# Projections of later batches from scaled fp16 parts in a transformer layer kernel

**Profiler page.** The page is one execution under the profiler, slowest core; times in us unless marked ns, Lnnn a source line. Parts: engine busy times, 40 slices in busy tenths (PEclk is TensorE's granted clock), DMA queues, the critical chain, the costliest instruction groups (busy, mean ns, idle before and its releaser), DMA issues.

```text
span 1886.2 us, 45836 instructions
## 1 busy us (share of the span) xinstructions
PE 1797.6 (95%) x19137; PEld 953.8 (51%) x19137; DVE 1402.3 (74%) x4347; ACT 837.4 (44%) x984; POOL 358.4 (19%) x358
## 2 busy tenths in 40 slices
PE   6799999999999999999999999999999999999898
PEld 3344655445554545545455455454555445554454
DVE  6876698857988489865897759986698856988234
ACT  1556322763247522564315742277322763237521
POOL 5213020222112220112201212022120231112100
PEclk8699999999999999999999999999999999999999
DMA  8421440224302433205232063121540214401000
GB/s 234 99 60 34 126 101 13 70 51 118 92 24 59 102 90 79 62 11 139 56 76 70 3 157 76 38 70 24 136 101 13 70 40 119 101 13 48 2 1 23
DMA packets 63150, 132.06 MB, mean 70 GB/s; under 512 B 10912, under 2 KB 30112, under 8 KB 56992
## 3 DMA queue, kind: packets, MB, share of 16 engines
q1 hardware_dynamic: 62944, 129.13, 27.2%
HBM read 69.60 MB, written 57.15 MB: 67 GB/s over the span
## 4 chain that ended last, share of the span: by engine, by line
PE 71%; DVE 11%; issue 6%; ACT 5%; DMA 3%; POOL 2%; SPq 1%; POOLq 0%; DVEq 0%; ACTq 0%
PE psum L550 21%; PE psum L520 18%; PE psum L622 9%; PE psum L509 6%; PE psum L536 6%; ACT region L805 4%; PE psum L474 4%; DVE mx L1117 3%; PE psum L451 3%; PE psum L440 3%; DMA k_st<-scratch 2%; PE psum L721 2%; DVE mx L1113 2%; DVE dump L1121 1%; POOL rstd L900 1%
## 5 line engine op out<-in xcount | busy, mean ns | idle before, releaser
L805 ACT ACTIVATE region<-psum 128x1024 f32<-128x1024 f32 x576 | 557.2, 1026 | 268.8 <-PE psum L550 268.3
L1117 DVE TENSOR_REDUCE mx<-psum 128x1 f32<-128x512 f32 (+2 forms) x1120 | 574.4, 525 | 97.1 <-PE psum L550 90.0
L520 PE MATMUL psum<-region,w 128*128 128x512 f16 x2048 | 519.8, 378 | 0.0
L550 PE MATMUL psum<-k_st,q_st 96*32 96x512 bf16 (+7 forms) x3768 | 456.3, 333 | 34.8 <-DVE mx L1113 7.9
L798 ACT ACTIVATE region<-psum 128x512 f16<-128x512 f32 x256 | 152.9, 597 | 556.8 <-PE psum L520 444.7
L550 PE MATMUL psum<-q_st,k_st 99*32 99x512 bf16 (+4 forms) x5976 | 326.8, 328 | 22.6 <-ACT region L805 11.0
L622 PE MATMUL psum<-region,v_all 128*32 128x256 f32 (+3 forms) x4096 | 321.6, 409 | 4.3 <-issue 2.2
L909 POOL TENSOR_SCALAR_AFFINE_SELECT region<-region 128x512 f32<-128x512 f32 x256 | 170.2, 684 | 742.9 <-ACT region L805 741.9
L520 PEld LDWEIGHTS psum<-region,w 128*128 128x128 f16 x2048 | 195.1, 97 | 213.4
L550 PEld LDWEIGHTS psum<-k_st,q_st 96*32 96x32 bf16 (+1 forms) x3768 | 151.9, 96 | 268.3 <-DVE mx L1121 57.1
L1121 DVE CUSTOM_DVE_ANT_0 dump<-psum,tri_sb 128x128 bf16<-128x128 f32 x896 | 235.6, 281 | 0.0
(11 more groups left out here) (94 smaller groups left out, 1254.3 us busy)
## 6 DMA issues: line engine op xcount, KB each, us to landing
scratch<-parts SPq DMA_DIRECT2D x62, 384.0 KB, 4.4
q_st<-scratch SPq DMA_DIRECT2D x31, 768.0 KB, 7.2
k_st<-scratch SPq DMA_DIRECT2D x31, 768.0 KB, 8.4
scratch<-parts SPq DMA_DIRECT2D x62, 256.0 KB, 4.5
region<-in_xt SPq DMA_DIRECT2D x8, 1024.0 KB, 11.6
x_res<-in_x SPq DMA_DIRECT2D x8, 1024.0 KB, 9.7
out<-y SPq DMA_DIRECT2D x16, 512.0 KB, 2.9
scratch<-parts SPq DMA_DIRECT2D x62, 128.0 KB, 4.3
```

What stands on the lines that cost most here:

```text
L520: mm = pe.matmul(psum[:, q, :], w1[:, c, o * P:(o + 1) * P], a[:, c, :], start=(c == 0 and i == 0), stop=(c == 7 and i == 1), skip_group_c ...
L550: mm = pe.matmul(psum[i:i + columns[0], bank, col:col + n], weights[..., at + i:at + i + columns[0]], moving, start=start, stop=stop, skip ...
L805: act.activation(probs[:, U % RING, 2 * h:2 * h + 2, :], psum[:, 2 * h:2 * h + 2, :], ACT.Exp, scale=SCALE).then_inc(exp_done, 1)
L1117: op = dve.tensor_reduce(mx[:, g % 2, j, t, a // BANK:a // BANK + 1], psum[:, bank, col:col + wide], AX.X, ALU.max)
```

**Starting point.**

| what | before |
|---|---|
| median of 3 runs | 1885.2 us (1879.8 to 1887.2) |
| profiled execution, own time | 1887.88 us |
| its span in the trace | 1886.2 us |
| TensorE matmuls busy | 1797.6 us, 95% |
| VectorE busy | 1402.3 us, 74% |
| ScalarE busy | 837.4 us, 44% |
| granted TensorE clock, mean | 0.981 of full speed |
| chain of waits: PE, DVE, issue, ACT, DMA | 71%, 11%, 6%, 5%, 3% |
| exponential of 1,024 columns (L805), mean | 1026 ns |
| `x_t` load (1,024 KB), issue to landing | 11.6 us median |

**Computes.**

```python
q = jnp.einsum('bsd,de->bse', x, wq).reshape(b, s, NUM_HEADS, hd).transpose(2, 0, 1, 3)
k = jnp.einsum('bsd,de->bse', x, wk).reshape(b, s, NUM_HEADS, hd).transpose(2, 0, 1, 3)
v = jnp.einsum('bsd,de->bse', x, wv).reshape(b, s, NUM_HEADS, hdv).transpose(2, 0, 1, 3)
q = _rope(q, THETA)
k = _rope(k, THETA)
scores = jnp.einsum('hbqd,hbkd->hbqk', q, k) * scale
scores = jnp.where(causal, scores, -jnp.inf)
attn = jax.nn.softmax(scores, axis=-1)
o = jnp.einsum('hbqk,hbkd->hbqd', attn, v)
...
x = _layernorm(x + _L0_attn_ref(x, L0_attn_wq, L0_attn_wk, L0_attn_wv, L0_attn_wo), axis=-1)
x = _layernorm(x + _L0_ffn_ref(x, ...), axis=-1)
```

**Modification.** For batches 1 to 7 both operands of every q, k and v projection are scaled by a power of two and split into two fp16 parts, and each fp32 product becomes three fp16 products. Batch 0 keeps the fp32 products.

The scale of `x_t` needs its largest absolute value. VectorE reduces it in four pieces of 512 columns, puts the per-partition maxima on a diagonal, TensorE spreads them over all partitions with a product with ones (the extra step `SCALES` of `maxima`, in all eight batches), and VectorE reduces again and forms the powers of two. ScalarE then rounds the scaled `x_t` to `x_h` in one instruction of 2,048 columns, and VectorE computes `x_l` in four pieces. In batch 0 the same is done for the three weights too. The factor back is applied in `copy_v` and in two of VectorE's rope operations, whose number stays the same. `w_qkv` now lies in the memory of `x1`. The load of `x_t` is issued ahead of the second output store and of `stack(b, 3)`.

```diff
+SCALES = (G - 1, None, 0)
...
+        if g == G - 1 and n == 12:
+            MX_ORDER.append(SCALES)
...
+SCALES_AT = MX_ORDER.index(SCALES)
+QUARTER = 512
+X_TOP_AT = tuple(SCALES_AT - 8 + 2 * i for i in range(4))
+X_LESS_AT = tuple(SCALES_AT + 10 + 2 * i for i in range(4))
+W_TOP_AT = tuple(SCALES_AT - 60 + 6 * i for i in range(3))
+W_LESS_AT = tuple(SCALES_AT + 11 + 2 * i for i in range(3))
+ROUND_X = (2, 1)
...
             def load_xt(nxt, f):
-                sp.wait_ge(qk_mm, nxt * 4)
+                if nxt == 1:
+                    sp.wait_ge(qk_mm, 4)
+                else:
+                    sp.wait_ge(xl_done, (nxt - 1) * 4)
...
                 max_rows(b, 1)
+                if not last:
+                    load_xt(b + 1, f)
                 if f is not None:
                     store_out(f, 1)
                 stack(b, 3)
-                if not last:
-                    load_xt(b + 1, f)
                 max_rows(b, 2)
...
+            XW = ((x_h, w_h), (x_h, w_l), (x_l, w_h))
+            WX = ((x_h, w_h), (x_l, w_h), (x_h, w_l))
...
                 for c in range(NC):
-                    mm = pe.matmul(psum[:, bank + h, :],
-                                   w_qkv[:, c, 1 + n % 2, (n // 2) * P:(n // 2 + 1) * P],
-                                   x_t[:, c, h * BANK:(h + 1) * BANK],
-                                   start=(c == 0), stop=(c == NC - 1), skip_group_check=True)
+                    for i, (xs, ws) in enumerate(((x_t, w_qkv),) if first(b) else WX):
+                        mm = pe.matmul(psum[:, bank + h, :],
+                                       ws[:, c, 1 + n % 2, (n // 2) * P:(n // 2 + 1) * P],
+                                       xs[:, c, h * BANK:(h + 1) * BANK],
...
+                    if (g, j, u) == SCALES:
+                        pe.wait_ge(diag_done, min(b + 1, B - 1))
+                        n0 = 0 if first(b) else 3
+                        pe.matmul(psum[:, mx_bank(b, e), n0 * P:4 * P], ones[:, :],
+                                  diags[:, n0:4, :].rearrange("p n d -> p (n d)"),
+                                  start=True, stop=True, skip_group_check=True).then_inc(mx_mm, 1)
...
+            def round_x(b):
+                act.wait_ge(up_done, b)
+                act.wait_ge(qk_mm, b * 4)
+                act.activation(x_h[:, :, :], x_t, ACT.Copy, scale=up[:, 3:4]).then_inc(xh_done, 1)
...
+                        if (g, u) == ROUND_X and not last:
+                            round_x(b + 1)
...
+            def top_of_x(b, i):
+                if i == 0:
+                    dve.wait_ge(xt_loaded, b * 16 + 16)
+                    dve.sem_inc(dve_passed, 1)
+                dve.tensor_reduce(x_tops[:, i:i + 1], quarter(x_t, i), AX.X, ALU.max,
+                                  apply_absolute_value=True).then_inc(x_top_done, 1)
...
+            def less_x(b, i):
+                dve.wait_ge(xh_done, b)
+                dve.wait_ge(up_done, b)
+                dve.scalar_tensor_tensor(out=quarter(x_l, i), in0=quarter(x_t, i), scalar=up[:, 3:4],
+                                         in1=quarter(x_h, i), op0=ALU.mult, op1=ALU.subtract).then_inc(xl_done, 1)
...
                 for e, (g, j, u) in enumerate(MX_ORDER):
+                    if first(b) and e in W_TOP_AT:
+                        top_of_w(W_TOP_AT.index(e))
+                    if first(b) and e in W_LESS_AT:
+                        less_w(W_LESS_AT.index(e))
+                    if e in X_TOP_AT and b < B - 1:
+                        top_of_x(b + 1, X_TOP_AT.index(e))
+                    if e in X_LESS_AT and b < B - 1:
+                        less_x(b + 1, X_LESS_AT.index(e))
+                    if (g, j, u) == SCALES:
+                        find_scales(b + 1, e)
+                        yield
+                        continue
```

More of the change, by code:

```diff
@@ L24 @@
 import numpy as np
-F32, BF16, F16, U8 = mybir.dt.float32, mybir.dt.bfloat16, mybir.dt.float16, mybir.dt.uint8
+F32, BF16, F16, U8, U32 = (mybir.dt.float32, mybir.dt.bfloat16, mybir.dt.float16, mybir.dt.uint8,
+                           mybir.dt.uint32)
 ALU, ACT, AX = mybir.AluOpType, mybir.ActivationFunctionType, mybir.AxisListType
@@ L50 @@
 W1_SCALE = 1.0 / 16
+TOP = 14
+EXPONENT = 0x7f800000
 OUT_FACTOR = 2.0 * 2.0 * 2.0 / W1_SCALE
@@ L160, in build @@
         psum = ctx.enter_context(nc.psum_tensor("psum", [P, 8, BANK], F32))
-        w_qkv = sb("w_qkv", [P, NC, 3, D], F32)
+        w_h = sb("w_h", [P, NC, 3, D], F16)
+        w_l = sb("w_l", [P, NC, 3, D], F16)
         w_o = sb("w_o", [P, NC, D], F32)
@@ L185, in build @@
         x1 = sb("x1", [P, T, D], F32)
+        w_qkv = x1[:, 0:NC * 3, :].rearrange("p (c n) d -> p c n d", c=NC)
+        x_h = sb("x_h", [P, NC, S], F16)
+        x_l = sb("x_l", [P, NC, S], F16)
+        ones = sb("ones", [P, P], F32)
+        x_tops = sb("x_tops", [P, 4], F32)
+        tops, top_max, bound, power, up = (sb("tops", [P, 4], F32), sb("top_max", [P, 4], F32),
+                                           sb("bound", [P, 4], F32), sb("power", [P, 4], F32), sb("up", [P, 4], F32))
+        down = sb("down", [P, 3], F32)
         v_all = sb("v_all", [P, T, H * V_ROW + 32 - V_ROW], F32)
@@ L194, in build @@
         swapped, turned, rest = rope_buf[:, 0, :], rope_buf[:, 1, :], rope_buf[:, 2, :]
+        diags = swapped[:, 0:4 * P].rearrange("p (n d) -> p n d", d=P)
         region = sb("region", [P, 8192], F32)
@@ L249, in build @@
         mx_mm, mx_read = sem("mx_mm"), sem("mx_read")
+        w_top_done, top_done, diag_done = sem("w_top_done"), sem("top_done"), sem("diag_done")
+        x_top_done = sem("x_top_done")
+        bound_done, power_done, up_done, down_done = (
+            sem("bound_done"), sem("power_done"), sem("up_done"), sem("down_done"))
+        xh_done, xl_done, wh_done, wl_done = sem("xh_done"), sem("xl_done"), sem("wh_done"), sem("wl_done")
         m_found = sem("m_found")
@@ L449, in project_v @@
                 for t in range(4 * h, 4 * h + 4):
+                    bank = t // 2 - (0 if first(b) else 2 * h)
                     for c in range(NC):
-                        mm = pe.matmul(psum[:, t // 2 - (0 if first(b) else 2 * h), (t % 2) * D:(t % 2 + 1) * D],
-                                       x_t[:, c, t * P:(t + 1) * P], w_qkv[:, c, 0, :],
-                                       start=(c == 0), stop=(c == NC - 1), skip_group_check=True)
+                        for i, (xs, ws) in enumerate(((x_t, w_qkv),) if first(b) else XW):
+                            mm = pe.matmul(psum[:, bank, (t % 2) * D:(t % 2 + 1) * D],
+                                           xs[:, c, t * P:(t + 1) * P], ws[:, c, 0, :],
+                                           start=(c == 0 and i == 0),
+                                           stop=(c == NC - 1 and (first(b) or i == len(XW) - 1)),
+                                           skip_group_check=True)
                 mm.then_inc(v_mm, 1)
@@ L459, in project_qk @@
                 if h == 0:
[L460 to L463, removed]
+                    if n == 0 and first(b):
+                        pe.wait_ge(xt_loaded, 16)
+                    elif n == 0:
+                        pe.wait_ge(xl_done, b * 4)
+                        if b == 1:
+                            pe.wait_ge(wl_done, 3)
+                        pe.wait_ge(mx_read, b * MXB)
                     elif n == 1:
@@ L473, in project_qk @@
                 for c in range(NC):
-                    mm = pe.matmul(psum[:, bank + h, :],
-                                   w_qkv[:, c, 1 + n % 2, (n // 2) * P:(n // 2 + 1) * P],
-                                   x_t[:, c, h * BANK:(h + 1) * BANK],
-                                   start=(c == 0), stop=(c == NC - 1), skip_group_check=True)
+                    for i, (xs, ws) in enumerate(((x_t, w_qkv),) if first(b) else WX):
+                        mm = pe.matmul(psum[:, bank + h, :],
+                                       ws[:, c, 1 + n % 2, (n // 2) * P:(n // 2 + 1) * P],
+                                       xs[:, c, h * BANK:(h + 1) * BANK],
+                                       start=(c == 0 and i == 0),
+                                       stop=(c == NC - 1 and (first(b) or i == len(WX) - 1)),
+                                       skip_group_check=True)
                 if h:
@@ L769, in copy_v @@
                 act.wait_ge(v_mm, b * 2 + h + 1)
+                if not first(b) and h == 0:
+                    act.wait_ge(down_done, b)
                 act.activation(v_ones[:, 4 * h:4 * h + 4, :, 0:HD],
                                psum[:, v0:v0 + 2, :].rearrange("p b (t h d) -> p (b t) h d", t=2, d=HD),
-                               ACT.Copy).then_inc(v_copied, 1)
+                               ACT.Copy, scale=1.0 if first(b) else down[:, 0:1]).then_inc(v_copied, 1)
             def turn_x1(f):
@@ L813, in copy_o @@
```

(69 more changed lines are left out.)

**Effect.** The kernel now needs 0.52% more time.

The changed kernel takes 1894.15 us (median of 8 runs, 1888.37 to 1896.54) against 1883.17 us before (8 runs, 1879.8 to 1888.45). The ratio is 1.0052, with a 95% interval of 1.0034 to 1.0070: it is slower by about half a per cent. The profiled execution took 1894.88 us, its span is 1893.2 us.

The account below looks back on a forecast made before the run. TensorE was taken to bound the kernel where its projections run. The terms, -35 products, +21 maximum and scales, +3.5 conversion, +2.5 spreading, +4 batch 0, -6 load, gave -10 us, hence 1876 us, range 1855 to 1897 us.

Parts of the forecast that it names:

- 31 us for the preparation: Costs set against the gain: maximum and scales 21 us, ScalarE's conversion 3.5, spreading product 2.5, batch 0 4.
- 41 us for the gain: Savings over the kernel: 35 us from the projections' products in seven batches, 6 us from the earlier load of x.
- The products save 5 us a batch, 35 us in all.: In the projections of seven batches, fp16 products save 3.3 us for q and k, about 1.8 us for v per batch.
- TensorE bounds the kernel where its projections run: At the projections TensorE is nearly full, so what they lose in length, 5 us a batch, should come off the span.
- The maximum and the scales reach TensorE with 3 us a batch.: Where VectorE and TensorE are coupled through two banks, 3 of about 4.5 us new work reach TensorE, 21 us in all.
- 2.5 us for the spreading product: TensorE's product that spreads the maxima over the partitions adds about 2.5 us in eight batches.
- The subtractions mostly fit, and ScalarE's rounding costs 0.5 us.: Four later subtractions mostly fit beside VectorE's 4.73 of 7 us; ScalarE's conversion delays scores 0.5 us, 3.5 in all.
- Batch 0 costs 4 us on top of its share of the other terms: Batch 0, with its weight maxima and VectorE as the slower engine, adds 4 us.
- The earlier load of x gives 6 us.: The fourth group's stack is left alone on the DMA queue; 6 us come off its wait of 11.5 us.
- The strongest way to a slower time: VectorE's 7 and ScalarE's 2 us reach TensorE each batch: 63 us cost, about 1910 us; slower by over 0.5%: 0.20.

Follow-up runs that it names:

- the products alone: The changed kernel with constant scales, with rounding and subtractions also left out and constant parts written once by GpSimd; 1854.02 us, ratio 0.9814 to the kernel before.

**Why the prediction was wrong.**

The forecast was 10 us less, about 1876 us; measured were about 10 us more, 1894.15 against 1883.17 us. The main cause: preparing the fp16 parts costs about 40 us, on VectorE and ScalarE in places where TensorE waits for them, while the products and the load order together save only about 30 us. With the parts held constant and their whole preparation left out, the kernel took 1854.0 us (1883.7 us for the kernel before beside it, ratio 0.9814, 0.9786 to 0.9843); with the scales constant, and so no search for the maximum and the scale, but with the rounding and the subtractions, 1874.2 us; with all of it 1894.2 us. The forecast had 31 us for the preparation and 41 us for the gain. In the traces the preparation is 14.3 us in batch 0 (240.5 to 254.8 us) and 4.9 us in each of batches 1 to 6 (means of 221.0 and 226.0 us), 44 us in all.

The steps of the forecast, one by one:

- **The products save 5 us a batch, 35 us in all.** Too much by a fifth. The first q and k projections gave 2.0 us and the v projections 1.7 us, which is 3.7 us where 3.4 us were forecast. The second q and k projections gave 0.4 us and not 1.6 us. The step that failed is "TensorE bounds the kernel where its projections run": ahead of the MLP it alternates with the transposition of x1, the result of the first layer norm, and waits for that norm. TensorE's wait for x1 went from 4.5 to 14.9 us over the span, and a fourth product added at this place, 1.73 us of work a batch, lengthened the stretch by only 0.4 us. So it is 4.0 us a batch, 28 us.
- **The maximum and the scales reach TensorE with 3 us a batch.** Right in mechanism and nearly in size. The stretch where VectorE was busy 10.20 of 10.91 us grew by 2.2 us, and constant scales shortened batch 2 by 2.7 us. In batches 1 to 6 that is 16 us; the forecast had 21 us for seven batches and 2.5 us for the spreading product.
- **The subtractions mostly fit, and ScalarE's rounding costs 0.5 us.** This step failed, by a factor of four. Leaving both out shortened batch 2 by 1.9 us (222.3 to 220.4 us), about 12 us in six batches, where 0.5 us a batch, 3.5 us in all, was forecast. The forecast read VectorE's free time from one window of 7 us, in which it was busy for 4.73 us. The 2.27 us left are two waits for TensorE:

```profile
831.38 0.36 DVE L1158 RECIPROCAL recip<-psum 128x32 f32<-128x32 f32 x1 [1.45 <-PE psum L440]
...
833.25 0.56 DVE L1117 TENSOR_REDUCE mx<-psum 128x1 f32<-128x384 f32 x1 [0.78 <-PE psum L550]
```

Over the whole stretch of the rounding and the subtractions VectorE had 4.4 of 21.56 us free, received 3.2 us more, and the stretch grew by 2.2 us. That the work didn't fit because the free time was a wait for TensorE is read from these rows; no run moved it elsewhere in these batches, and none separates the rounding's share from the subtractions'.

- **Batch 0 costs 4 us on top of its share of the other terms**, by which the forecast had about 8 us for it. The largest miss: measured were 14.3 us against the products alone, 12.9 us of them in units 18 to 26, where the rounding and the subtractions stand. VectorE gets about 12 us of new work in batch 0, by the durations in the trace: seven maxima of 0.66 to 0.68 us, seven subtractions of 0.74 us or more, and the wide forms of the scale search (0.95 and 0.69 us). ScalarE gets 3.9 us and waited 4.5 us for a scale that VectorE had not formed. The forecast had no term for this wait, nor for TensorE's clock, whose mean was 0.86 in these units (1.00 before), by estimate 5 us. With the weights' share left out batch 0 was 6.0 us shorter; with the rounding two units later its stretch from unit 18 to 26 was 3.5 us shorter.
- **The earlier load of x gives 6 us.** Nearly right: alone on the kernel before it gave about 4 us (ratio 0.9979, 0.9967 to 0.9992). The load of x landed in 4.9 us after the change and in 11.6 us before.
- **The strongest way to a slower time**, that all the new work reaches TensorE, named the right cause and was too hard: VectorE and ScalarE got about 9 us a batch and 4.9 us reached TensorE.

In sum: -28 and about -4 us from products and load, +16 for the scales, +12 for rounding and subtractions, +14 for batch 0: +10 us, where the medians say +11. Single traces carry stalls of 2 to 4 us in changing batches, and a lower clock behind some of them, so the sums by batch are no finer than that.

**What to carry to other kernels.**

When work moves from a full engine to one that shares its pace through few buffers, cost the new work in the stretch where it is placed and look who ends the idle time there: free time that is a wait for the first engine may not take new work. In this kernel 4.4 us were free, 3.2 us of work came, and the stretch grew by 2.2 us. Give the first pass, where one-time work falls (14.3 us here against 4.9 us in a later batch), a sum of its own. And ask for each place where an engine gets faster what the next instruction there waits for: a chain through the norm took three quarters of the gain at one of four places.

**What the runs showed of the hardware.**

A wait of TensorE can cost more than its own length, as the clock falls behind it. After TensorE had been busy 0.72 of 3.00 us, the following 4 us were granted at 0.50 (1.2 GHz) and the next 4 us at 0.79; over units 18 to 26 of batch 0 the mean was 0.86, where the kernel before had 1.00. Eight products of the same form took 1.92 us at 0.50 and 1.03 us at 1.00.

In several traces TensorE stood still inside a run of score products, with no wait that the profile names ("issue" in the row). In the changed kernel's batch 5 it was 2.45 us, and one product of 16 came after it:

```profile
1263.44 0.22 PE L600 MATMUL psum<-q_st,k_st 99*32 99x128 bf16 x1 [2.45 <-issue]
```

The DMA engines had moved over 200 GB/s until about 0.5 us before the stall, and little during it. The queue that carries instructions started a packet at 1260.95 us, and the stall began at 1261.00 us. A packet and a stall fall together in the same way in the last batch with constant scales (1689.18 and 1689.21 us) and with the products alone (1672.65 and 1672.74 us). This fits with TensorE waiting for its own instructions, whose packet came late behind the data; no run tested it.
